# A fused cross-attention kernel on 8 cores: value slots cleared later on GpSimd, small groups' sums moved to GpSimd, value copies in one instruction each

### What is the reference?

```python
q = _heads(hidden_states @ to_q_w)                      # x: (16, 128, 320), weights 320 x 320
h_txt = _sdpa(q, _heads(ehs_txt @ to_k_w), _heads(ehs_txt @ to_v_w))   # context: (16, 128, 512)
h_obj = _sdpa(q, _heads(ehs_obj @ to_k_object_w), _heads(ehs_obj @ to_v_object_w))
h_oth = _sdpa(q, _heads(ehs_oth @ to_k_others_w), _heads(ehs_oth @ to_v_others_w))
h_ip = _sdpa(q, _heads(ehs_ip @ to_k_ip_w), _heads(ehs_ip @ to_v_ip_w))
out = _merge(h_txt) + _merge(h_obj) + _merge(h_oth) + _merge(h_ip)
out = out @ to_out_w + to_out_b
out = out + residual
```

### Which lines change?

GpSimd clears `sel_v` and `c_v` before it builds the masks, and clears `v_pad` only once the copies of the query weights' slice 1 are done. The layout of `v_pad` is changed so that one ScalarE instruction copies the values of all heads, in place of two. The sums of the small groups' exponentials go from one VectorE reduction to two GpSimd additions (pairs, then pairs of pairs). ScalarE takes the exponentials of unit 2 before those of the small groups. VectorE sums the image group of the last unit ahead of the second addition of maxima to queries, and the text group behind it, the reverse of before. TensorE's turned scores of units 2 and 3 wait for each half of the queries instead of for both.

```diff
--- before.py
+++ after.py
@@ -116,6 +116,7 @@
         m_g = sb("m_g", [128, 2, NC, 2, HP * B])
         z_g = sb("z_g", [128, 2, NC, 2, HP * B])
 
+        half_sums = sb("half_sums", [128, N_SETS * 2 * B * HP])
         vs_part = sb("vs_part", [128, C])
         c_v = sb("c_v", [128, KC, S])
         v_pad = sb("v_pad", [128, B, STRIPS * SLOT])
@@ -144,7 +145,7 @@
         ones_set, ident_set, blocks_set, groups_set, row_set, half_set, selk_set, sel_cleared, sel_set, cleared, sums_set = (
             sem(n) for n in ("ones_set", "ident_set", "blocks_set", "groups_set", "row_set", "half_set", "selk_set",
                              "sel_cleared", "sel_set", "cleared", "sums_set"))
-        sum_cleared, spread_set = sem("sum_cleared"), sem("spread_set")
+        sum_cleared, spread_set, pair_sums = sem("sum_cleared"), sem("spread_set"), sem("pair_sums")
         rest_set, turned_set, cv_cleared, cv_set, kp_set, small_keys_set = (
             sem(n) for n in ("rest_set", "turned_set", "cv_cleared", "cv_set", "kp_set", "small_keys_set"))
         wq_set = [sem(f"wq_set{k}") for k in range(3)]
@@ -263,14 +264,13 @@
 
         def in_slots(to, of):
 
-            yield (view(to, (WIDTH, HP), (HP * WIDTH, 2), (1, HD)),
-                   view(of, (2 * HD, HP), (HD, 2), (1, HD)))
-            yield (view(to[:, 2 * HP * WIDTH:], (WIDTH, HP // 2), (1, HD)),
-                   view(of[:, 256:], (HD, HP // 2), (1, HD)))
+            return (view(to, (WIDTH, STRIPS), (STRIPS * WIDTH, 2), (1, HD)),
+                    view(of, (2 * HD, STRIPS), (HD, 2), (1, HD)))
 
         def slot_of(b, strip, e):
 
-            first = strip * SLOT + e * STRIP
+            c, s = strip // 4, strip % 4
+            first = (8 + s) * WIDTH + e * (STRIPS * WIDTH - HD) if c == 2 else c * STRIPS * WIDTH + s * SLOT + e * STRIP
             return v_pad[:, b, first:first + STRIP]
 
         def sets(x):
@@ -431,6 +431,7 @@
             def turned_scores_of(c):
 
                 for e in range(2):
+                    pe.wait_ge(m_out[c], 2 if c == 0 else e + 1)
                     for b in range(B):
                         i = e * B + b
                         for j in range(2):
@@ -553,7 +554,6 @@
             pe.wait_ge(q_cleared, 1)
             turn_maxima(0)
             values_a((2, 3))
-            pe.wait_ge(m_out[0], 2)
             pe.wait_ge(sub_small, 1)
             pe.wait_ge(sub_2, 1)
             pe.wait_ge(kp_set, 1)
@@ -569,7 +569,6 @@
             pe.wait_ge(p_exp[0], 2)
             pe.wait_ge(sums_set, 2)
             sum_groups()
-            pe.wait_ge(m_out[1], 2)
             turned_scores_of(1)
             pe.wait_ge(z_inv, 1)
             pe.wait_ge(spread_set, G + 1)
@@ -628,9 +627,8 @@
                 nc.scalar.activation(oT[:, c, b, :], heads_at(c, b), ACT.Copy).then_inc(ot_out[c], 1)
 
             def values_out(at, b, rows, done):
-                for to, of in in_slots(v_pad[rows, b, :], at[rows, :]):
-                    copied = nc.scalar.activation(to, of, ACT.Copy)
-                copied.then_inc(done, 1)
+                to, of = in_slots(v_pad[rows, b, :], at[rows, :])
+                nc.scalar.activation(to, of, ACT.Copy).then_inc(done, 1)
 
             act.dma_start(xq[2][:, :], xq_d[256:C]).then_inc(x_in[2], 16)
             nc.scalar.preload_act_table_set("natural_log_exp_and_others")
@@ -660,9 +658,9 @@
             act.wait_ge(max_small, 1)
             act.wait_ge(q_cleared, 1)
             nc.scalar.activation(group_rows(0, 2), view(m_g[:, 1, 0, 0, :], (HP * B, 2), (1, HP * B)), ACT.Copy).then_inc(row_small, 1)
+            first_exponentials(2)
             act.wait_ge(sub_small, 1)
             nc.scalar.activation(p_small[:, :], p_small[:, :], ACT.Exp, scale=SCALE).then_inc(exp_small, 1)
-            first_exponentials(2)
             act.wait_ge(cleared, 1)
             act.wait_ge(va_done, 1)
             values_out(va_at, 1, slice(64, 128), va_out)
@@ -821,8 +819,6 @@
             last_differences(0)
             first_sums(3)
             first_sums(2)
-            dve.wait_ge(exp_small, 1)
-            nc.vector.tensor_reduce(all_sets(z_g), sets_by_key(p_small), AX_X, ALU.add).then_inc(sum_small, 1)
             dve.wait_ge(z_log, 1)
             logs = view(z_g[:, 0, 1, 0, :], (NC * 2 * HP * B, 2), (1, 2 * HP * B))
             nc.vector.tensor_scalar_mul(logs, logs, -1.0 / SCALE).then_inc(z_step, 1)
@@ -832,10 +828,9 @@
                 nc.vector.tensor_tensor(group_rows(1, 2 * size), view(m_g[:, size, 1, 0, :], (HP * B, 2), (1, HP * B)),
                                         view(z_g[:, size, 1, 0, :], (HP * B, 2), (1, HP * B)), ALU.add).then_inc(z_row, 1)
             dve.wait_ge(exp_2, 1)
-            for g in range(2):
-                nc.vector.tensor_reduce(of_unit(z_g, 4, g), of_group(p_2, g), AX_X, ALU.add).then_inc(sum_2, 1)
-                if g == 0:
-                    maxima_beside_queries(1)
+            nc.vector.tensor_reduce(of_unit(z_g, 4, 1), of_group(p_2, 1), AX_X, ALU.add).then_inc(sum_2, 1)
+            maxima_beside_queries(1)
+            nc.vector.tensor_reduce(of_unit(z_g, 4, 0), of_group(p_2, 0), AX_X, ALU.add).then_inc(sum_2, 1)
             dve.wait_ge(sum_2, 2)
             dve.wait_ge(sum_small, 1)
             inverse = view(z_g[:, 0, 2, 0, :], (NC * 2 * HP * B, 2), (HP * B, 2), (1, 2 * EB))
@@ -863,6 +858,8 @@
             nc.gpsimd.affine_select(ident[:, :], ones[:, :], [[-1, 128]], ALU.is_equal, 0.0, base=0,
                                     channel_multiplier=1).then_inc(ident_set, 1)
             nc.gpsimd.memset(sum_of[:, :, :], 0.0).then_inc(sum_cleared, 1)
+            nc.gpsimd.memset(sel_v[:, :], 0.0).then_inc(sel_cleared, 1)
+            nc.gpsimd.memset(c_v[:, :, :].rearrange("p k t -> p (k t)"), 0.0).then_inc(cv_cleared, 1)
             pool.wait_ge(row_set, 1)
             for g, (first, n) in enumerate(PLACES[0]):
                 nc.gpsimd.tensor_copy(view(ind[:, 0, 0, first:], (S, EB), (1, n)), view(row_of[:, g:], (2 * G, EB), (0, n))).then_inc(ind_set, 1)
@@ -871,9 +868,8 @@
                     first, n = 0, N_LEFT
                 nc.gpsimd.tensor_copy(view(spread_1[:, 0, first:], (S, 2), (1, n)),
                                       view(row_of[:, 2 * G + g % G:], (B * 2 * G, 2), (0, n))).then_inc(spread_set, 1)
-            nc.gpsimd.memset(sel_v[:, :], 0.0).then_inc(sel_cleared, 1)
+            pool.wait_ge(wq_set[1], 2)
             nc.gpsimd.memset(v_pad[:, :, :].rearrange("p b n -> p (b n)"), 0.0).then_inc(cleared, 1)
-            nc.gpsimd.memset(c_v[:, :, :].rearrange("p k t -> p (k t)"), 0.0).then_inc(cv_cleared, 1)
             pool.wait_ge(rest_set, 1)
             pool.wait_ge(groups_set, B * G)
             pool.wait_ge(sum_cleared, 1)
@@ -908,8 +904,13 @@
                                             over_keys(m_g, n, g), ALU.add).then_inc(s_sub[n - 2], 1)
             pool.wait_ge(small_keys_set, 4)
             nc.gpsimd.tensor_copy(kp[:, :, :, N_LEFT:N_LEFT + N_SML], kx[:, :, :, 1, N_BIG:S]).then_inc(kp_set, 1)
+            pool.wait_ge(exp_small, 1)
+            by_set = view(p_small[:, 0:], (BLOCK // 2, N_SETS), (B * HP, N_SML // 2), (1, B * HP))
+            pairs = view(half_sums[:, 0:], (B * N_SML * 2, N_SETS), (B * HP, 2), (1, B * HP))
+            nc.gpsimd.tensor_tensor(pairs, by_set[:, :, 0:2, :], by_set[:, :, 2:4, :], ALU.add).then_inc(pair_sums, 1)
+            pool.wait_ge(pair_sums, 1)
+            nc.gpsimd.tensor_tensor(all_sets(z_g), pairs[:, :, 0, :], pairs[:, :, 1, :], ALU.add).then_inc(sum_small, 1)
             pool.wait_ge(inv_2, 1)
-            pool.wait_ge(exp_small, 1)
             for g in range(2):
                 n = N_SML // 2
                 nc.gpsimd.tensor_tensor(placed((N_BIG + g * n, N_LEFT + g * n), n),
```

### What did one profiled run look like?

How to read it: one execution, slowest core, us unless ns; L and a number is a source line. 1 busy time by engine, 2 the same in 40 slices (tenths; PEclk the granted TensorE clock), 3 DMA queues, 4 the chain that set the end, 5 groups by cost and what they waited for, 6 DMA issues and landing times.

```text
span 49.0 us, 1392 instructions; the slowest of 8 cores (45.6 to 49.0 us)
## 1 busy us (share of the span) xinstructions
PE 43.0 (88%) x566; PEld 31.8 (65%) x566; DVE 29.3 (60%) x77; ACT 21.0 (43%) x43; POOL 17.7 (36%) x43
## 2 busy tenths in 40 slices
PE   1999389999999999999999999999689799999500
PEld 1999174757479999683975864743369685786300
DVE  0850935296230087969949599997899994000700
ACT  0810343005700000377914639999774977204000
POOL 4799930420099304204079940000005980000000
PEclk9999999999999999999999999999999999999999
DMA  0299789999999999998998620000000000000052
GB/s 0 38 275 232 183 249 309 296 298 303 326 318 330 338 347 305 351 318 290 323 214 225 180 76 20 0 13 0 0 0 0 0 13 0 0 0 0 0 201 66
DMA packets 3397, 7.89 MB, mean 161 GB/s; under 512 B 384, under 2 KB 1536, under 8 KB 3392
## 3 DMA queue, kind: packets, MB, share of 16 engines
q1 hardware_dynamic: 3312, 7.67, 52.9%
q10 hardware_dynamic: 80, 0.15, 1.4%
HBM read 7.49 MB, written 0.33 MB: 159 GB/s over the span
## 4 chain that ended last, share of the span: by engine, by line
PE 58%; ACT 14%; DVE 10%; DMA 8%; issue 3%; DVEq 1%
PE ps L331 17%; DMA xq<-in_xq 8%; PE ps L354 7%; ACT pT L624 6%; PE ps L339 5%; PE ps L415 4%; PE ps L496 4%; PE ps L365 4%; PE ps L386 3%; DVE wq L775 3%; PE ps L440 2%; PE ps L450 2%; PE ps L427 2%; ACT pT L692 2%; PE ps L475 2%
## 5 line engine op out<-in xcount | busy, mean ns | idle before, releaser
L331 PE MATMUL ps<-xq,wq 128*128 128x256 f32 (+1 forms) x18 | 8.4, 624 | 1.0 <-DVE wq L775 1.0
L331 PEld LDWEIGHTS ps<-xq,wq 128*128 128x128 f32 (+1 forms) x18 | 5.0, 306 | 4.0 <-issue 2.2
L502 PE MATMUL ps<-zeros 128*128 128x64 bf16 x76 | 4.2, 241 | 1.1 <-DVE zeros L759 1.1
L502 PEld LDWEIGHTS ps<-zeros 128*128 128x128 bf16 x76 | 4.1, 129 | 1.1 <-DVE zeros L759 1.1
L907 POOL TENSOR_TENSOR s<-s,m_g 128x616 f32<-128x616 f32 (+1 forms) x4 | 3.8, 992 | 2.1 <-ACT s L613 2.1
L624 ACT ACTIVATE pT<-ps 128x1024 f32<-128x1024 f32 x4 | 3.9, 1022 | 0.7 <-PE ps L440 0.7
L915 POOL TENSOR_TENSOR p<-p_small,z_g 128x32 f32<-128x32 f32 x2 | 1.0, 516 | 8.5 <-DVE z_g L842 8.5
L607 ACT ACTIVATE qs<-ps,half_of 128x256 f32<-128x256 f32 x6 | 2.5, 471 | 3.3 <-PE ps L331 3.2
L705 DVE SCALAR_TENSOR_TENSOR kx<-ps,half_of,ind 128x240 f32<-128x240 f32 x4 | 1.6, 463 | 3.5 <-PE ps L365 3.5
L751 DVE TENSOR_TENSOR res<-ps,xb 128x160 f32<-128x160 f32 (+1 forms) x3 | 1.0, 372 | 4.5 <-PE ps L496 4.5
L757 DVE COPY wkh<-wk 128x256 f32<-128x256 f32 x8 | 2.7, 396 | 1.5 <-DMA wk<-in_wk 1.5
(11 more groups left out here) (102 smaller groups left out, 88.3 us busy)
## 6 DMA issues: line engine op xcount, KB each, us to landing
wks<-in_wks SPq DMA_DIRECT2D x2, 640.0 KB, 9.2
wvs<-in_wvs SPq DMA_DIRECT2D x2, 640.0 KB, 12.5
wv<-in_wv SPq DMA_DIRECT2D x2, 640.0 KB, 16.2
wk<-in_wk SPq DMA_DIRECT2D x4, 256.0 KB, 7.9
xq<-in_xq SPq DMA_DIRECT2D x2, 288.0 KB, 5.3
cc<-in_cc SPq DMA_DIRECT2D x1, 512.0 KB, 7.5
wo<-in_wo SPq DMA_DIRECT2D x2, 160.0 KB
xn<-in_xn SPq DMA_DIRECT2D x1, 320.0 KB, 14.2
```

What stands on the lines that cost most here:

```text
L331: mm = nc.tensor.matmul(turned_at(c), wq[rows, k, c * 128:(c + 1) * 128], xq[k][:, 0:T2], start=(k == 0), stop=(k == 1))
L502: nc.tensor.matmul(ps[:, 7, 0:WARM], zeros[:, :], zeros[:, 0:WARM], start=True, stop=True)
```

### How long did it take before?

| | us |
|---|---|
| median of 3 runs (lowest, highest) | 51.25 (51.2, 52.66) |
| profiled execution's own time | 51.08 |
| span of its slowest core (core 1) | 49.0 |
| spans of cores 1, 2, 7 | 49.0, 48.8, 48.9 |
| spans of cores 0, 3, 4, 5, 6 | 45.6 each |
| TensorE busy on core 1 | 43.0 (88%) |
| VectorE busy | 29.3 (60%) |
| ScalarE busy | 21.0 (43%) |
| GpSimd busy | 17.7 (36%) |

### What was expected?

The prediction took the slowest core, projecting queries at TensorE's lower clock level after an idle gap, to bound the kernel. It summed 51.25 - 3.4 - 0.2 - 0.15 = 47.5 us, range 47.0 to 50.3.

### What happened to the run time?

Change in run time: -4.3%.

| | before | after |
|---|---|---|
| median of all runs, us | 51.2 (6 runs, 50.99 to 52.66) | 49.74 (6 runs, 48.86 to 53.35) |
| runs compared, us | 50.99 to 51.25 | 48.98, 49.01, 48.86 |
| ratio after / before | | 0.957, 95% interval 0.954 to 0.961 |
| span of the slowest core, us | 49.0 (profiled execution) | 46.9, 46.9, 46.8 (runs compared) |

The account below looks back on a forecast made before the run.

Parts of the forecast that it names:

- What bounds the time: Query projection: the slowest core's time counts; three of eight cores project at 1.2 GHz, 7.74 us against 4.31.
- The main cause: Before query projection: VectorE's weight copies share time with GpSimd's value-slot clearing, 1.44 us, leaving TensorE idle 0.99 us.
- The earlier start: Query projection: with the clearing later, two copies take about 0.65 us; projection begins near 5.45 instead of 6.28.
- What a fast core gains: Up to the key weights' copies at 12.40 to 13.56: most of the 0.83 us is taken back, 0.3 stay.
- The late pieces: Late in the kernel, group sums and turned-query additions: split wait and smaller sum ahead give 0.1 to 0.2 us.
- the small sums moved to GpSimd: Small groups' exponential sums: the moved sums lie beside other waits, with no term in the sum.
- The slow projection's 3.4 us: Query projection: the 3.4 us between slow and fast cores go, the clock being high then or soon after.
- the two smaller terms: The forecast sum's 0.2 us for the earlier start and 0.15 us for the late group sums and split wait.

### Why was the prediction right, and where it was wrong?

**What bounds the time.** The prediction held that the slowest core was slow because TensorE projected the queries at the lower of its two clock levels there, not because of the work itself. That was right. Before, the 16 projection matmuls took 7.5 to 7.7 us on three cores and 4.31 us on five, and the spans were 48.8 to 49.0 us against 45.6. After, no core was busy with them for more than 5.0 us, and the slowest span of the runs compared was 46.9 us. The Trainium skill, "TensorE: Matmul & The Clock Gate", section "Part 1: The HAM clock gate", has a default level of 1.2 GHz that activity lifts to 2.4, in windows that run free of the kernel's start. By that rule the same kernel comes out differently from core to core, and the trace agrees: cores with the same idle time of 1.0 us lay at either level, and which ones changed from run to run. It does not bear out the lifting: three cores ran their projection back to back from 6.28 us and came up only near 13 us. The mean granted clock of 1.000 that the profile gives for those cores does not show the level; their weight loads do, a median of 331 ns against 188.

**The main cause.** The prediction traced the low level to a wait of TensorE's: GpSimd's clearing of the value slots, with a small clearing right behind it, held VectorE's copies of the first query weights until about 6.2 us, so TensorE idled for 1.0 us behind its warm-up, and in every one of 26 runs some core, by its span of 48.4 us or more, then projected at the low level. That was right, but for the copies being held until the clearings ended, where the prediction had the two engines share the time; it is shown four ways. The clearing order alone, put into the kernel before, gives 48.07 us (ratio 0.944). All the rest of the change without it gives 51.18 us (ratio 1.0035). The old kernel with 94 warm-up matmuls instead of 76, which leaves the late weights but lets the warm-up run up to them or closer to them, gives 48.35 us (ratio 0.949). The changed kernel with 0.75 us of useless VectorE work ahead of the copies, which brings back the idle time without the late clearing, takes 50.8 to 51.1 us in eight of ten runs. What the prediction did not have is the second condition: only cores whose 76 warm-up matmuls had taken 4.23 or 4.24 us, the clock not having risen within them, projected slowly behind the gap; in the profiles, cores with warm-ups of 4.15 us or less never did.

**The earlier start.** VectorE's two copies of the first query weights were put at 0.65 us, the start of the projection near 5.45, and the idle gap at almost nothing. The copies took 0.57 us, and the projection began between 4.8 and 6.05 us, by when the weights landed. The gap was 0.2 us or less on five cores of the profiled execution and 0.53, 0.58 and 0.99 us on three, which were spared because their clock had already risen. So this was right on most cores, and no slow projection was left on any.

**What a fast core gains.** Here the prediction failed. It took 45.6 us, the span of the five fast cores in one profile, for what the slowest core would come to, and 0.2 us off that for the earlier start, as on one core the last key weights were copied at 12.40 to 13.56 us. The slowest core took 46.9 us. The step that failed was to take one profile's landing times for those of the slowest core. Landings differ: TensorE's first scores began between 14.7 and 15.6 us on the eight cores after, at 14.6 on all fast cores before. The cores after waited 0.2 to 1.3 us in all for copies of key weights, and cores 4, 5 and 6 (spans 46.3 to 46.6 us) another 0.3 to 0.6 us for value weights. On the slowest core of a second profile of the changed kernel the wait for key weights was 1.7 us, behind a transfer of 9.8 us. In the profile before no fast core waited for either, but other runs of the kernel before had such cores too, hidden behind the slow projections: among the cores under 48 us the slowest of each run took 45.7 to 47.1 us, with a median of 46.1 us in 19 runs on one chip and of 46.7 us in 7 on another. On the first chip the clearing order alone came to 46.1 us, on the second the changed kernel to 46.8. So the earlier start gave the slowest core nothing, and the 1.3 us between 45.6 and 46.9 are for the most part not lost by the change: they lie in the best case having been taken for the worst. What sets the landings, and why they differ between the chips, was not tested.

**The late pieces.** The group sums taken in another order and TensorE's wait for each half of the queries were to give 0.15 us late in the kernel, the small sums moved to GpSimd nothing. From the first scores to the transposition of the last unit the core took 20.77 us in place of 20.83: 0.06 us. The size was too large: VectorE had 0.6 us less to do, but idled for 0.94 us instead of 0.40 until ScalarE's logarithms were there, and TensorE then waited 0.59 us for VectorE's scaled scores, which ended just as late. In whole runs nothing of it is left: side by side the changed kernel took 48.9 us and the clearing order alone 48.8 us. Part of the reason lies outside the spans. Between the slowest core's span and the execution's time lie 1.97 to 2.03 us on average in the kernel before, with the clearing order alone and with the longer warm-up, but 2.10 to 2.12 us in the three kernels that hold the rest of the change. That is 0.1 us which the prediction put at nothing; what it is spent on was not tested.

**The sum.** 51.2 - 49.0 = 2.2 us, where 3.4 + 0.2 + 0.15 = 3.75 were forecast. The slow projection's 3.4 us are there core by core, but the slowest core kept only 2.1 of them (49.0 - 46.9), and the two smaller terms came to nothing. The forecast of 47.5 us was 1.5 us too low. Its range of 47.0 to 50.3 us held the time, but the landings that make up most of the miss were not among its terms, so that it held is in part luck.

**Left open.** The rest of the change without the clearing was slower by 0.35%, about 0.2 us, beyond its interval. Of that 0.14 us is the time outside the spans, 2.11 us against 1.97; its cause stays open. And the low level can come back later: on core 0 of the profiled execution after, TensorE waited 0.66 us for value weights until 26.04 us, and its granted clock was 0.50 from 26.4 to 29.0 us. Its span was 48.6 us. Whether the change makes this likelier, no run here settles.

### What carries over to other kernels?

Look at the spans and the durations of the same matmuls on every core before reading a chain of waits: when two groups of cores differ by a factor near two in one stage, the clock level there can be worth more than any wait on the page of the slowest core, here 3.4 us. Keep TensorE busy from its warm-up into the first real matmuls, either by getting the operands there sooner or by making the warm-up as long as the wait; here the second way, one constant, gave about as much as the first (ratio 0.949 against 0.944). And when a stage is freed on the slowest core, price the next wait by its worst case over all cores and several runs, not by one core's.

### What did the hardware show that I had not expected?

- VectorE's copies beside GpSimd's clearings were not slowed but blocked: begun at 3.96 and at 4.79 us on two cores, both ended at 6.23, across two clearings back to back that ended at 5.90.
- The length of the warm-up tells whether the clock rose within it. 76 small matmuls took 3.6 to 4.24 us. Every core seen in a profile to project slowly had needed 4.23 or 4.24, and every core at 4.15 or below projected at the high level, even after idling for 1.61 us. A warm-up of 4.23 or 4.24 us with a gap of 1.0 us behind it came out either way: of the six such cores in the profile before, three were slow and three fast.
- A core that enters the projection at the low level without an idle gap rises within it, for 0.1 to 0.8 us in all (16 matmuls in 4.4 to 5.1 us); one that enters it after a gap of 0.8 to 1.0 us may stay low for nearly all of the 7.5 to 7.9 us.
